# Sixty-six units of the softmax maxima at written-out places between the scores

## The chip, the core and the metric

The kernel runs on one core of a Trainium2 chip. Its time is the device time of one execution in microseconds (us). The kernel before takes 1982.73 us, the median of three runs (1982.4 to 1984.71 us). One more execution was profiled; every row shown here is from that one.

## The reference

The input x has 8 batches of 512 tokens with 256 channels, the context 8 batches of 1601 tokens with 128 channels. The part that matters here is the attention: 16 heads of 16 channels, once causal over the tokens themselves and once over the context, each with its own softmax.

```python
q, k, v = _heads(x @ Wq + bq), _heads(x @ Wk + bk), _heads(x @ Wv + bv)
att = jnp.where(causal, jnp.einsum('bhqd,bhkd->bhqk', q, k) * scale, -jnp.inf)
y = jnp.einsum('bhqk,bhkd->bhqd', jax.nn.softmax(att, axis=-1), v)
qc, kc, vc = _heads(x @ Wcq + bcq), _heads(ctx @ Wck + bck), _heads(ctx @ Wcv + bcv)
attc = jnp.einsum('bhqd,bhkd->bhqk', qc, kc) * scale
y = y + jnp.einsum('bhqk,bhkd->bhqd', jax.nn.softmax(attc, axis=-1), vc)
```

x enters it through a layernorm, the sum y is projected (`@ Wp + bp`) and added to x. A second layernorm and a small recurrent network over the 8 batches (three gates, then a last tanh) follow; the change doesn't touch them.

## The kernel before

The program has three stages: the projections (to about 228 us of the span), the attention (to about 1700 us), and the recurrent part. The change is in the attention.

**Steps and tiles.** One step of the attention is one batch and four of its heads (`G = 4`); there are 32 steps. A step has 17 tiles of keys: tiles 0 to 3 are the 128-key tiles of the causal part, whose scores have 512, 384, 256 and 128 columns (queries), and tiles 4 to 16 are those of the context, with 512 columns each; the last holds 65 keys. Scores lie transposed, keys on partitions, and the maximum of each row of the softmax must therefore be known beforehand. It is computed one step ahead, in a second pass over the scores that is thrown away, and comes into the real scores as two extra rows of the queries (`MAX_ROW`).

**What each engine does for a tile.** TensorE (PE) writes the scores of a tile, one matmul for each head h into PSUM bank h (`scores`, L937). ScalarE (ACT) takes the exponential of each (`exp_tile`, L773). For the causal tiles GpSimd (POOL) zeroes what lies above the diagonal (L634). TensorE multiplies with the values (`products`, L958): eight matmul records, two for each head.

**Places.** TensorE's order in a step is a double loop: for each tile t five places p = 0 to 4. Places 0 to 3 hold the score of tile t + 1 for head p (for t = 16 the score of the next step's tile 0). Place 4 holds the products of tile t - 1 (for t = 0 those of the step before). After each place TensorE issues the maxima units that were dealt to the place numbered 5 t + p, from 0 to 84.

**Maxima units.** A step deals 66 units, in the fixed order `STEP_ORDER`, numbered 0 to 65:

- units 0 to 2 and 4 to 12: the causal maxima of the next step (`smax`, L975), per head one unit with 128 + 384 columns, one with 256 and one with 512;
- unit 3, `CMAX_T`: four small matmuls (L992) that turn the negated context maxima of this step into rows;
- units 13 to 18 and 20 to 61: the context maxima of the next step (`cmax`, L980), 512 keys each;
- unit 19, `SMAX_T`: the same turning (L992) for the next step's causal maxima;
- units 62 to 65 (`crem`, L985): the last 65 keys of each of the four heads, for one tile of queries.

The units share three PSUM banks in turn. Unit n waits (`misc_used`) until what unit n - 3 wrote has been read: by VectorE (DVE), which takes the maximum (L1266 for `smax`, L1277 for `cmax`, L1281 for `crem`), or, for the two turning units, by ScalarE, which copies the rows to SBUF (`copy_maxima`, L784). After the last `crem` VectorE joins the maxima and splits them in two bf16 parts (L1286, L1218, L1220); `CMAX_T` of the following step waits for that. Two small DMAs of the SP queue (L459) then carry the copied rows into the queries, and the first score of tile 4, or of tile 0, waits for them (`maxrow_set`).

**ScalarE's order.** In tile t it takes the four exponentials, then a copy of the accumulated output after tiles 1 and 5 (`copy_output`, L791), then after tile 1 the copy that needs `CMAX_T`, and after tile `SMAX_T_TILE` the copy that needs `SMAX_T`. `SMAX_T_TILE` is the tile in whose places `SMAX_T` was dealt.

**Two waits between TensorE and ScalarE.** A score of tile t + 1 for head h goes into the bank that the exponential of tile t for head h reads, so it waits for that exponential:

```python
if guarded:
    pe.wait_ge(probs_ready, (s * KTILES + t - 1) * G + h + 1)
```

And ScalarE's copy of the turned rows waits for the turning unit before it goes on to the next tile's exponentials:

```python
if t == SMAX_T_TILE and not end:
    copy_maxima(0, s + 1, unit_of(b, g, SMAX_T))
```

**What dealt the units before.** `dealt_units` went through the 85 places with two running sums, TensorE's and VectorE's work by prices for each item, and dealt the next unit as long as VectorE's share of its total was not above TensorE's. VectorE's list (`DVE_ORDER`) holds the units and five pieces of output work between them; it sets VectorE's own order. In the last of the 32 steps only `CMAX_T` is dealt, at place 0.

Of the kernel before, what the change touches and what calls it, by code (L numbers as in the profile page):

```python
# [28 lines left out]
B, T, C = 8, 512, 256  # L29
# [3 lines left out]
P = 128  # L33
# [4 lines left out]
G = 4  # L38
# [11 lines left out]
KTILES = NQ + KT_C  # L50
# [8 lines left out]
BANK = 512  # L59
NFULL = S // BANK  # L60
REM = S - NFULL * BANK
# [7 lines left out]
def block_kernel(nc, x, ctx_t, w_proj, w_ctx, w_p, w_ffn, b_cols, b_rows, out):  # L69
# [8 lines left out]
    with es:  # L78
# [205 lines left out]
        SELF_MAX = [("smax", h, qts) for h in range(G) for qts in ((0, 2), (1,), (3,))]  # L284
        CROSS_MAX = [("cmax", h, qt, c) for h in range(G) for qt in range(NQ) for c in range(NFULL)]
        CROSS_MAX += [("crem", qt) for qt in range(NQ)]
        SMAX_T, CMAX_T = ("smax_t",), ("cmax_t",)
        PRE_UNITS = SELF_MAX + CROSS_MAX[:6] + [SMAX_T] + CROSS_MAX[6:]
        STEP_ORDER = PRE_UNITS[:3] + [CMAX_T] + PRE_UNITS[3:]
        STEP_UNITS = len(STEP_ORDER)  # L290
# [29 lines left out]
        PLACES = G + 1  # L320
# [7 lines left out]
        def tile_of(t):  # L328

            if t < NQ:  # L330
                return False, t, t * P, P
            return True, t - NQ, 0, P if t - NQ < KT_C - 1 else LAST
# [5 lines left out]
        DVE_ORDER = []  # L338
# [1 line left out]
            DVE_ORDER += ([OUTPUT_PIECES[k]] if k in OUTPUT_PIECES else []) + [(k, u)]  # L340


        PE_COLUMN, DVE_COLUMN, DVE_FIXED = 1 / 2.4, 1 / 0.96, 65

        def dve_price(u):
            if u in (SMAX_T, CMAX_T):
                return 0
            widths = {"smax": [(qt + 1) * P for qt in u[-1]] if u[0] == "smax" else [], "cmax": [BANK], "crem": [G * REM]}[u[0]]
            price = sum(w * DVE_COLUMN + DVE_FIXED for w in widths)

            return price + 10 * DVE_FIXED * (u in (SELF_MAX[-1], CROSS_MAX[-1]))

        def pe_price(u):
            widths = {"smax": [(qt + 1) * P for qt in u[-1]] if u[0] == "smax" else [], "cmax": [BANK], "crem": [G * REM],
                      "smax_t": [BANK], "cmax_t": [BANK]}[u[0]]
            return sum(widths) * PE_COLUMN

        def dve_item_price(item):
            if len(item) == 2:
                return dve_price(item[1])  # L360
            return 2 * DVE_FIXED if item[0] == "invert" else T * DVE_COLUMN + DVE_FIXED

        def place_price(t, place):

            _, _, lo, _ = tile_of((t - 1) % KTILES if place == G else (t + 1) % KTILES)
            return (T - lo) * PE_COLUMN * (4 if place == G else 1)

        def dealt_units(last):

            dealt = [[] for _ in range(PLACES * KTILES)]  # L370
            if last:
                dealt[0].append((0, CMAX_T))
                return dealt
            pe_total = sum(place_price(t, p) for t in range(KTILES) for p in range(PLACES)) + sum(map(pe_price, STEP_ORDER))
            dve_total = sum(map(dve_item_price, DVE_ORDER))
            pe, dve, todo = 0.0, 0.0, list(DVE_ORDER)
            for at in range(len(dealt)):
                pe += place_price(*divmod(at, PLACES))
                while todo and (dve / dve_total <= pe / pe_total or at == len(dealt) - 1):
                    item = todo.pop(0)  # L380
                    dve += dve_item_price(item)
                    if len(item) == 2:
                        dealt[at].append(item)
                        pe += pe_price(item[1])
            return dealt

        SMAX_T_TILE = next(n // PLACES for n, units in enumerate(dealt_units(False)) for _, u in units if u == SMAX_T)

        block = es.enter_context(nc.Block())
# [1086 lines left out]
```

## Time and profile before

| | |
|---|---|
| median of three runs | 1982.73 us |
| the profiled execution | 1983.02 us |
| its span, first to last instruction | 1981.3 us |
| TensorE matmuls busy | 1924.1 us (97%) |
| TensorE weight loads busy | 720.5 us (36%) |
| VectorE busy | 1615.9 us (82%) |
| ScalarE busy | 1249.0 us (63%) |
| GpSimd busy | 344.3 us (17%) |

Between the profiled execution's time and its span lie 1.7 us. Busy shares are averages over the three stages. A matmul's row is longer than the time that it keeps TensorE from the next one, because matmuls are pipelined: rows overlap, and a wait shows as a longer distance between two starts before it shows as idle time. In what follows a "distance" is from one start to the next start on the same engine.

### The profile page before, as it was taken

Reading aid. Unit: us, or ns where it says so; the run is one execution under the profiler, and the core shown is the slowest. Engines: PE = TensorE matmul, PEld = TensorE weight load, DVE = VectorE, ACT = ScalarE, POOL = GpSimd, SP = SyncE. Lnnn points to the kernel's source line nnn. Section 1 sums busy time; section 2 is a strip of 40 time slices with the busy share of each in tenths; the row PEclk is TensorE's granted clock in tenths of the full one; section 3 lists DMA queues with packets and bytes.
Section 4 is the critical chain, followed back from the end, with each engine's and each line's share of the span. In section 5 each row is a group of like instructions: output and inputs, shape, how many; then the busy total and the mean of one; then the engine's idle time right before and its main releaser. Section 6 shows DMA issues by size and latency. Waiting matters only on the chain.

```text
span 1981.3 us, 32221 instructions
## 1 busy us (share of the span) xinstructions
PE 1924.1 (97%) x10784; PEld 720.5 (36%) x10784; DVE 1615.9 (82%) x3635; ACT 1249.0 (63%) x2542; POOL 344.3 (17%) x442
## 2 busy tenths in 40 slices
PE   8999999999999999999999999999999999999995
PEld 5666323333333333333333333333333333355552
DVE  6888989999998999999999999989999999333344
ACT  3444157777777777777777777777777777711222
POOL 6666520011101000000000111100010001121110
PEclk9999789999999999999999999999999999999997
DMA  6999842222222222222222222222222210021113
GB/s 228 331 331 341 294 118 65 65 65 65 70 74 76 73 78 81 65 65 65 65 65 65 65 65 74 77 75 75 74 78 65 65 69 16 4 66 32 42 64 85
DMA packets 122165, 189.81 MB, mean 96 GB/s; under 512 B 17441, under 2 KB 91681, under 8 KB 121761
## 3 DMA queue, kind: packets, MB, share of 16 engines
q1 hardware_dynamic: 119712, 184.27, 29.6%
q0 software_dynamic: 1584, 1.57, 0.5%
q10 hardware_dynamic: 720, 2.11, 0.3%
q8 instruction: 80, 1.31, 0.3%
q14 instruction: 69, 0.56, 0.1%
HBM read 117.28 MB, written 65.88 MB: 92 GB/s over the span
## 4 chain that ended last, share of the span: by engine, by line
PE 91%; DVE 6%; ACT 1%; issue 1%; DMA 0%; DVEq 0%; SPq 0%; ACTq 0%
PE ps L958 25%; PE ps L937 21%; PE ps L980 18%; PE ps L1086 4%; PE ps L868 4%; PE ps L1094 4%; PE ps L975 4%; DVE mx_c L1277 3%; PE ps L1016 3%; PE ps L880 2%; PE ps L863 2%; PE ps L883 1%; ACT o_sb L791 1%; DVE ps L1266 1%; PE ps L985 1%
## 5 line engine op out<-in xcount | busy, mean ns | idle before, releaser
L773 ACT ACTIVATE probs<-ps 128x512 f32<-128x512 f32 (+4 forms) x2176 | 1037.6, 571 | 383.4 <-PE ps L937 383.4
L1277 DVE TENSOR_REDUCE mx_c<-ps 128x1 f32<-128x512 f32 x1536 | 957.6, 681 | 103.7 <-PE ps L980 100.3
L980 PE MATMUL ps<-kc_sb,cq_sb 96*128 96x512 bf16 x1536 | 543.2, 391 | 0.6 <-DVE mx_c L1277 0.4
L937 PE MATMUL ps<-cq_sb,kc_sb 98*128 98x512 bf16 (+1 forms) x1664 | 540.5, 379 | 1.1 <-issue 0.9
L958 PE MATMUL ps<-probs,v_sb 128*17 128x512 f32 (+4 forms) x4352 | 531.8, 561 | 2.7 <-issue 0.2
L980 PEld LDWEIGHTS ps<-kc_sb,cq_sb 96*128 96x128 bf16 x1536 | 123.8, 97 | 461.3 <-issue 217.5
L1266 DVE CUSTOM_DVE_ANT_0 ps<-ps,mask_qk 128x128 f32<-128x128 f32 (+3 forms) x512 | 235.5, 521 | 26.3 <-PE ps L975 23.3
L937 PEld LDWEIGHTS ps<-cq_sb,kc_sb 98*128 98x128 bf16 (+1 forms) x1664 | 162.5, 100 | 192.2 <-ACT probs L773 52.0
L634 POOL TENSOR_SCALAR_AFFINE_SELECT probs<-probs 128x512 f32<-128x512 f32 x128 | 81.2, 635 | 823.7 <-ACT probs L773 823.7
L975 PE MATMUL ps<-k_sb,q_sb 96*128 96x128 bf16 (+3 forms) x512 | 129.7, 309 | 15.1 <-DVE mx_s L1266 13.4
L958 PEld LDWEIGHTS ps<-probs,v_sb 128*17 128x17 f32 (+1 forms) x4352 | 72.3, 95 | 177.2 <-ACT probs L773 116.2
L641 POOL TENSOR_TENSOR o_t<-o_t,rec 128x256 f32<-128x256 f32 x64 | 39.7, 620 | 492.8 <-DVE rec L1235 492.8
L937 PE MATMUL ps<-q_sb,k_sb 98*128 98x256 bf16 (+3 forms) x512 | 121.1, 305 | 0.0
L839 ACT ACTIVATE gate<-ps,half_cols 128x512 f32<-128x512 f32 x32 | 22.0, 687 | 153.8 <-PE ps L1094 153.8
L868 PE MATMUL ps<-xt,wproj 128*128 128x512 f32 x192 | 90.3, 592 | 0.8 <-issue 0.8
L1086 PE MATMUL ps<-xt,wffn 128*128 128x512 f32 x192 | 83.8, 593 | 1.2 <-issue 1.2
L1094 PE MATMUL ps<-ct,wffn 128*128 128x512 f32 x192 | 84.9, 592 | 0.0
L975 PEld LDWEIGHTS ps<-k_sb,q_sb 96*128 96x128 bf16 x512 | 41.2, 98 | 115.3 <-issue 52.9
L1306 DVE TENSOR_TENSOR hx_all<-ps,rows 128x512 f32 (+1 forms) x16 | 11.1, 692 | 87.8 <-PE ps L1016 87.8
L1266 DVE DVE_READ_ACCUMULATOR2_ANT mx_s<- 128x1 f32 x512 | 73.0, 142 | 0.0
L745 ACT ACTIVATE kc_st<-ps,cols 128x401 bf16<-128x401 f32 (+1 forms) x64 | 38.1, 599 | 44.8 <-PE ps L863 40.7
L604 POOL TENSOR_TENSOR kc_st<-rest,kc_st 128x401 bf16<-128x401 f32 (+1 forms) x64 | 57.2, 894 | 49.9 <-DVE kc_st L1154 49.9
(96 smaller groups left out, 1429.7 us busy)
## 6 DMA issues: line engine op xcount, KB each, us to landing
kc_sb<-kc_d SPq DMA_DIRECT2D x192, 200.1 KB, 3.1
kc_d<-kc_st SPq DMA_DIRECT2D x16, 1200.8 KB, 6.0
v_d<-v_st SPq DMA_DIRECT2D x8, 2312.0 KB, 11.0
v_sb<-v_d SPq DMA_DIRECT2D x32, 578.0 KB, 4.4
k_sb<-k_d SPq DMA_DIRECT2D x192, 64.0 KB, 2.7
q_sb<-q_d SPq DMA_DIRECT2D x192, 64.0 KB, 2.5
cq_sb<-cq_d SPq DMA_DIRECT2D x192, 64.0 KB, 2.3
ctx_in<-in_ctx_t SPq DMA_DIRECT2D x8, 800.5 KB, 13.0
```

What stands on the lines that cost most here:

```text
L634: nc.gpsimd.affine_select(out=diagonal, in_=diagonal, compare_op=ALU.is_ge, fill=0.0, base=0, pattern=[[0, G], [1, P]], channel_multiplier ...
L773: nc.scalar.activation(buf[0:keys, h, lo:T], ps[0:keys, h, lo:T], ACT.Exp, scale=float(1.0 / np.sqrt(D))).then_inc(probs_ready, 1)
L868: mm = nc.tensor.matmul(ps[:, bank, :], wproj[:, (W_Q, W_K, W_CQ)[which], k, m * P:(m + 1) * P], xt[:, k, :], start=(k == 0), stop=(k == N ...
L937: nc.tensor.matmul(ps[0:keys, h, lo:T], lhs[g][0:ROWS_M, h, j * P:j * P + keys], rhs[g][0:ROWS_M, h, lo:T], start=True, stop=True).then_in ...
L958: mm = nc.tensor.matmul(ps[32 * h:32 * h + DA, ACC_BANK, lo:T], v_sb[g % 2][0:keys, t, h, :], buf[0:keys, h, lo:T], start=first, stop=last ...
L975: mm = nc.tensor.matmul(bank[:, at:at + w], q_sb[ng][0:ROWS, h, qt * P:w], k_sb[ng][0:ROWS, h, 0:w], start=True, stop=True)
L980: mm = nc.tensor.matmul(bank[:, :], cq_sb[ng][0:ROWS, h, qt * P:(qt + 1) * P], kc_sb[ng][0:ROWS, h, c * BANK:(c + 1) * BANK], start=True, ...
L1016: mm = nc.tensor.matmul(bank[:, tt * C:(tt + 1) * C], src_t[:, c, t * P:(t + 1) * P], w[:, c, :], start=(c == 0), stop=(c == NC - 1))
L1086: nc.tensor.matmul(ps[:, m * 3 + k, :], wffn[:, g, c, m * P:(m + 1) * P], xt2[:, c, :], start=(c == 0), stop=False)
L1094: mm = nc.tensor.matmul(ps[:, m * 3 + k, :], wffn[:, U_OFF + g, c, m * P:(m + 1) * P], ct[:, c, :], start=False, stop=(c == NC - 1))
L1266: ins = nc.vector.tensor_tensor_reduce(out=bank[:, at:at + w], in0=bank[:, at:at + w], in1=mask_qk[:, T - w:T], scale=1.0, scalar=MASKED, ...
L1277: nc.vector.tensor_reduce(out=mx_c[:, c, qt * G + h:qt * G + h + 1], in_=bank[:, :], op=ALU.max, axis=AX.X).then_inc(used, 1)
```

## The change

The prices and the running sums go. A table `UNIT_PLACES` gives the place of each of the 66 units. The order of the units, the three banks, what each unit computes, VectorE's list and the last step stay; the instructions of ScalarE, VectorE, GpSimd and SP stand in the same order as before. `SMAX_T` moves from place 30 to place 34, and `SMAX_T_TILE` is 6 in both. Most units move three to five places later, which is up to one tile.

```diff
-        PE_COLUMN, DVE_COLUMN, DVE_FIXED = 1 / 2.4, 1 / 0.96, 65
-
-        def dve_price(u):
...
+        UNIT_PLACES = [2, 3, 4, 5, 7, 9, 9, 10, 15, 16, 17, 20, 22, 25, 26, 26, 31, 32, 34, 34, 34, 35,
...
+        assert len(UNIT_PLACES) == STEP_UNITS
 
         def dealt_units(last):
...
             if last:
                 dealt[0].append((0, CMAX_T))
                 return dealt
-            pe_total = sum(place_price(t, p) for t in range(KTILES) for p in range(PLACES)) + sum(map(pe_price, STEP_ORDER))
-            dve_total = sum(map(dve_item_price, DVE_ORDER))
-            pe, dve, todo = 0.0, 0.0, list(DVE_ORDER)
-            for at in range(len(dealt)):
-                pe += place_price(*divmod(at, PLACES))
-                while todo and (dve / dve_total <= pe / pe_total or at == len(dealt) - 1):
-                    item = todo.pop(0)
-                    dve += dve_item_price(item)
-                    if len(item) == 2:
-                        dealt[at].append(item)
-                        pe += pe_price(item[1])
+            for k, (at, u) in enumerate(zip(UNIT_PLACES, STEP_ORDER)):
+                dealt[at].append((k, u))
             return dealt
```

The changed file is 27 lines shorter, so its lines in the attention read 27 lower than those of before (L937 is L910, L958 is L931, L975 is L948, L980 is L953, L985 is L958, L992 is L965).

**Around `SMAX_T`.** TensorE's order in a step of before, from the last score ahead of tile 4's products to the products of tile 5; L937 are scores, L958 products, L980 `cmax` units, L992 is `SMAX_T`:

```order
L937 MATMUL ps<-cq_sb,kc_sb 128x512
L958 MATMUL ps<-probs,v_sb 17x512 x4
L980 MATMUL ps<-kc_sb,cq_sb 128x512 x2
L937 MATMUL ps<-cq_sb,kc_sb 128x512
L992 MATMUL ps<-ident_b,neg_b 8x128 x4
L937 MATMUL ps<-cq_sb,kc_sb 128x512
L980 MATMUL ps<-kc_sb,cq_sb 128x512
L937 MATMUL ps<-cq_sb,kc_sb 128x512 x2
L980 MATMUL ps<-kc_sb,cq_sb 128x512
L958 MATMUL ps<-probs,v_sb 17x512 x4
```

The four scores between the two products are those of tile 7, and `SMAX_T` stands behind the first of them. The changed kernel, from the products of tile 5 to those of tile 6 (L931 products, L953 `cmax`, L965 `SMAX_T`, L910 scores):

```order
L931 MATMUL ps<-probs,v_sb 17x512 x4
L953 MATMUL ps<-kc_sb,cq_sb 128x512
L965 MATMUL ps<-ident_b,neg_b 8x128 x4
L953 MATMUL ps<-kc_sb,cq_sb 128x512
L910 MATMUL ps<-cq_sb,kc_sb 128x512
L953 MATMUL ps<-kc_sb,cq_sb 128x512
L910 MATMUL ps<-cq_sb,kc_sb 128x512 x3
L953 MATMUL ps<-kc_sb,cq_sb 128x512 x2
L931 MATMUL ps<-probs,v_sb 17x512 x4
```

`SMAX_T` now stands behind the products of tile 5, and the scores that follow it (L910) are those of tile 8: one unit lies between it and the first of them, where before the rest of tile 7's scores, four units and the products of tile 5 did.

**The end of a step.** TensorE's order in tile 16 of before; L937 are the next step's first scores, L985 the `crem` units, L958 the products of tile 15:

```order
L980 MATMUL ps<-kc_sb,cq_sb 128x512 x2
L937 MATMUL ps<-q_sb,k_sb 128x512
L985 MATMUL ps<-kc_sb,cq_sb 128x65 x4
L937 MATMUL ps<-q_sb,k_sb 128x512
L985 MATMUL ps<-kc_sb,cq_sb 128x65 x4
L937 MATMUL ps<-q_sb,k_sb 128x512
L985 MATMUL ps<-kc_sb,cq_sb 128x65 x4
L937 MATMUL ps<-q_sb,k_sb 128x512
L985 MATMUL ps<-kc_sb,cq_sb 128x65 x4
L958 MATMUL ps<-probs,v_sb 17x512 x4
L937 MATMUL ps<-q_sb,k_sb 128x384
```

The same tile in the changed kernel, where L953 are `cmax` units, L958 the `crem` units and L931 the products:

```order
L910 MATMUL ps<-q_sb,k_sb 128x512
L953 MATMUL ps<-kc_sb,cq_sb 128x512
L910 MATMUL ps<-q_sb,k_sb 128x512
L953 MATMUL ps<-kc_sb,cq_sb 128x512
L910 MATMUL ps<-q_sb,k_sb 128x512
L953 MATMUL ps<-kc_sb,cq_sb 128x512
L910 MATMUL ps<-q_sb,k_sb 128x512
L953 MATMUL ps<-kc_sb,cq_sb 128x512
L931 MATMUL ps<-probs,v_sb 17x512 x4
L958 MATMUL ps<-kc_sb,cq_sb 128x65 x16
L910 MATMUL ps<-q_sb,k_sb 128x384 x3
```

The four `crem` units moved from between the scores to one place behind the products, and four `cmax` units took their places.

**Around `CMAX_T`.** TensorE's order in tile 0 of the next step, before, from the products of the step's last tile on (L975 are `smax` units):

```order
L958 MATMUL ps<-probs,v_sb 17x512 x4
L975 MATMUL ps<-k_sb,q_sb 128x512
L992 MATMUL ps<-ident_b,neg_b 8x128 x4
L975 MATMUL ps<-k_sb,q_sb 128x128
L975 MATMUL ps<-k_sb,q_sb 128x384
L975 MATMUL ps<-k_sb,q_sb 128x256
L937 MATMUL ps<-q_sb,k_sb 128x256
```

The same stretch in the changed kernel:

```order
L931 MATMUL ps<-probs,v_sb 17x512 x4
L948 MATMUL ps<-k_sb,q_sb 128x512
L910 MATMUL ps<-q_sb,k_sb 128x256
L965 MATMUL ps<-ident_b,neg_b 8x128 x4
L910 MATMUL ps<-q_sb,k_sb 128x256 x2
L948 MATMUL ps<-k_sb,q_sb 128x128
L948 MATMUL ps<-k_sb,q_sb 128x384
L910 MATMUL ps<-q_sb,k_sb 128x256
```

`CMAX_T` moved behind one more score, and the two units that were queued right behind it moved apart.

## Rows read from the trace of the kernel before

**Rows 1.** One stretch by engine: length, then busy us (instructions), granted clock, DMA share, GB/s.
```profile
400.00:800.00 400.00, 395.28 (x2533) 122.96 (x2532) 362.99 (x821) 299.22 (x628) 39.94 (x62) 1.00 0.25 72
```

**Rows 2.** One line's instructions, 300 to 1691 us: count, duration, first and last start.
```profile
L1286 DVE TENSOR_REDUCE mx_cr<-mx_c x31: 259/261/264, 306.6 to 1690.2; 128x16 f32<-128x64 f32 x31
```

**Rows 3.** Timeline of PE around `SMAX_T`: start us, us, engine line op, count [idle before].
```profile
872.04 0.38 PE L937 MATMUL ps<-cq_sb,kc_sb 98*128 98x512 bf16 x1
872.50 1.05 PE L958 MATMUL ps<-probs,v_sb 128*17 128x512 f32 x8
...
874.24 0.39 PE L992 MATMUL ps<-ident_b,neg_b 128*8 128x128 bf16 x4
874.56 0.39 PE L937 MATMUL ps<-cq_sb,kc_sb 98*128 98x512 bf16 x1
874.78 0.38 PE L980 MATMUL ps<-kc_sb,cq_sb 96*128 96x512 bf16 x1
...
875.44 0.38 PE L980 MATMUL ps<-kc_sb,cq_sb 96*128 96x512 bf16 x1
875.75 1.05 PE L958 MATMUL ps<-probs,v_sb 128*17 128x512 f32 x8
...
877.17 0.60 PE L937 MATMUL ps<-cq_sb,kc_sb 98*128 98x512 bf16 x2
```

**Rows 4.** Timeline of ACT over the same stretch.
```profile
871.77 0.68 ACT L791 ACTIVATE o_sb<-ps 128x512 f32<-128x512 f32 x1
872.25 2.16 ACT L773 ACTIVATE probs<-ps 128x512 f32<-128x512 f32 x4
874.66 0.59 ACT L784 ACTIVATE neg<-ps 8x512 bf16<-8x512 f32 x1 [0.26 <-PE ps L992]
875.16 2.00 ACT L773 ACTIVATE probs<-ps 128x512 f32<-128x512 f32 x4
```

**Rows 5.** Timeline of PE in tile 16, the end of a step.
```profile
857.60 0.38 PE L937 MATMUL ps<-q_sb,k_sb 98*128 98x512 bf16 x1
857.99 0.30 PE L985 MATMUL ps<-kc_sb,cq_sb 96*128 96x65 bf16 x4
858.13 0.38 PE L937 MATMUL ps<-q_sb,k_sb 98*128 98x512 bf16 x1
858.59 0.29 PE L985 MATMUL ps<-kc_sb,cq_sb 96*128 96x65 bf16 x4
...
860.14 0.34 PE L937 MATMUL ps<-q_sb,k_sb 98*128 98x384 bf16 x1
```

**Rows 6.** Timeline of DVE, from the last context maxima to the next step's first.
```profile
845.37 5.56 DVE L1277 TENSOR_REDUCE mx_c<-ps 128x1 f32<-128x512 f32 x9 [0.35 <-PE ps L980]
...
858.45 1.43 DVE L1281 TENSOR_REDUCE mx_c<-ps 128x4 f32<-128x260 f32 x4
...
860.89 0.30 DVE L1266 CUSTOM_DVE_ANT_0 ps<-ps,mask_qk 128x128 f32<-128x128 f32 x1
...
861.62 0.14 DVE L1266 DVE_READ_ACCUMULATOR2_ANT mx_s<- 128x1 f32 x1
```

**Rows 7.** Timeline of PE behind `CMAX_T`.
```profile
862.54 0.39 PE L992 MATMUL ps<-ident_b,neg_b 128*8 128x128 bf16 x4
862.86 0.39 PE L975 MATMUL ps<-k_sb,q_sb 96*128 96x128 bf16 x2
863.61 0.28 PE L975 MATMUL ps<-k_sb,q_sb 96*128 96x256 bf16 x1 [0.36 <-DVE mx_s L1266]
```

**Rows 8.** Timeline of PE in one tile of the context stretch.
```profile
834.33 0.38 PE L937 MATMUL ps<-cq_sb,kc_sb 98*128 98x512 bf16 x1
834.62 0.39 PE L980 MATMUL ps<-kc_sb,cq_sb 96*128 96x512 bf16 x1
```

**Rows 9.** Timeline of ACT and PE in the last step: the maxima's way.
```profile
1693.80 0.57 ACT L784 ACTIVATE neg<-ps 8x512 bf16<-8x512 f32 x1
...
1696.78 1.02 PE L937 MATMUL ps<-cq_sb,kc_sb 98*128 98x512 bf16 x4 [0.30 <-issue]
```

## The prediction on record

> **What bounds the kernel now.** I read three views: the busy time of a stretch, to see which engines are near their limit; then the timelines of TensorE, ScalarE and VectorE side by side for one step, to see who waits where; then the last step, where hardly any units stand and a wait that is hidden elsewhere shows.
>
> A step takes 46.12 us: thirty distances of the same line, from 306.6 to 1690.2 us [rows 2]. In 400 us TensorE is busy 395.3, VectorE 363.0, ScalarE 299.2, at the full granted clock of 1.00, which is the 2.4 GHz level [rows 1]. Per step that is VectorE 41.9 us busy and 4.3 us idle. TensorE's 99% is not proof that it never waits, since its rows overlap; its distances are. A score or a context unit of 512 columns holds it for 0.22 us (874.56 to 874.78), 0.31 if products follow (875.44 to 875.75), `SMAX_T` for 0.32 (874.24 to 874.56), and from 875.75 to 877.17 lie one tile's products and two units, so the products take 1.42 - 0.44 = 0.98 [rows 3]. Almost every start in a step stands at these distances. The exceptions are the waits, and they are few:
>
> - 0.15 us before tile 4's products (0.46 where 0.31 is due, 872.04 to 872.50), which need ScalarE's copy that ends at 871.77 + 0.68 = 872.45 [rows 3, 4];
> - 0.17 and 0.24 us behind two scores of tile 16, 0.39 and 0.46 us before the next `crem` where 0.22 is due [rows 5];
> - 0.53 us behind `CMAX_T`: the second of the units that begin at 862.86 (its start is some 0.06 later, 128 columns) and its own 0.16 for 384 columns end at 863.08, but the next starts at 863.61, released by VectorE [rows 7];
> - in the context stretch 0.07 where a score is followed after 0.29 instead of 0.22 [rows 8]; there are three of that size and one of 0.02 in a step, 0.25 in all.
>
> Together 0.15 + 0.41 + 0.53 + 0.25 = 1.34 us. So TensorE's own work is 46.12 - 1.34 = 44.78 us a step, and no order of the same instructions can go below that. The most that a better dealing could win is 31 x 1.34 = 42 us (31 of the 32 steps deal units).
>
> **The change, part by part.** No instruction is added or removed; TensorE's order alone changes. I walk through a step with the distances above and ask at each wait whether it is met.
>
> *Context stretch (tiles 6 to 15).* VectorE takes 0.62 us for a unit (nine in 5.56) [rows 6]. A unit needs the bank of the one three earlier, free about 0.07 after VectorE is done with it. In a tile with four units (2.82 us of TensorE) VectorE works 2.48, with five (3.04) 3.10; tiles 12 and 14 have five, with four on both sides, and the products give VectorE time to catch up. Following units 36 to 61, each bank is free before its place, closest at the fourth unit of a tile (free at 1.51 us after the tile's first score, due at 1.53). The 0.25 us go. If one of them stays in each tile of five it is 0.1 back.
>
> *Tile 16.* Count from its first score. Scores and four `cmax` alternate to 1.53, the products begin at 1.84 and the `crem` at 2.82. VectorE begins with the unit ahead of the tile at 0.2, and five units of 0.62 take it to 3.3. The first two `crem` go through; the third, due at 3.08, needs the bank of the last `cmax`, 3.3 + 0.07: 0.30 wait. The fourth needs the first `crem` read, 0.36 of VectorE's time (1.43 for four): 3.74 instead of 3.51, 0.23. Sum 0.53 against 0.41 today. The same walk for today's order gives 0.11 and 0.27 where the trace has 0.17 and 0.24, so I trust it to about 0.1.
>
> *`CMAX_T`.* The four `crem` are read at 4.75. From the end of the last to the first `smax` VectorE needs 1.01 (858.45 + 1.43 to 860.89), and that two-part unit is done 0.87 later (861.62 + 0.14) [rows 6]: 6.63. `CMAX_T`, now one unit further on, waits for exactly this bank: 6.70. TensorE leaves the last `crem` at 3.74 + 0.13 = 3.87 and would be there at 3.87 + 2.40 (today's 860.14 to 862.54, the same scores, units and products) [rows 5, 7] + 0.12 for the additional score of 256 columns = 6.39. Wait 0.31. Today's 0.53 there goes, since no four units stand in one place.
>
> *The maxima's way to tile 4.* Each us that `CMAX_T` is late is late for the first score of tile 4. In the last step that way is bare: the copy ends at 1694.37, the score starts at 1696.78, 2.41 us later, after an idle 0.30 [rows 9]. `CMAX_T` to the copy's start takes 0.42 and the copy 0.59 [rows 3, 4], so the score may start 3.42 after `CMAX_T`. TensorE's work between them in the new order comes to some 3.6. Just hidden; I take 0, at worst 0.3 a step.
>
> *Tile 4's products.* More units now lie between the scores of tile 4 and these products (1.5 us instead of 1.1), so ScalarE's eight exponentials and its copy are done some 0.3 ahead. The 0.15 goes.
>
> *`SMAX_T`.* This decides. ScalarE goes through exponentials of tile 6, copy of the turned rows, exponentials of tile 7, in that order, and today already stands 0.26 us idle before that copy [rows 4]. After `SMAX_T` starts on TensorE it takes 0.42 to the copy's start (874.24 to 874.66), 0.50 to the first exponential (875.16), 0.56 for it (four in 2.00 at distances of 0.48) and 0.05 until TensorE goes on (872.45 to 872.50): 1.53 us until the first score of tile 8 may start. Today that score comes 2.93 us after `SMAX_T` (877.17), 1.40 to spare. In the new order only one unit lies between: 0.32 + 0.22 = 0.54. TensorE waits 0.99. Scores 2 to 4 of the tile then need exponentials that come every 0.48: a unit and a score cover 0.44 of the first, a score 0.22 of each of the others, so 0.04 + 0.26 + 0.26 more. Sum 1.55 us a step. Bounds: 0.99 if only the first wait counts, 1.75 if the copy is waited for whole and the exponential takes 0.1 longer, as in the queued rows (2.16 for four). VectorE has nothing to do in that time, but with 4.3 us idle a step it doesn't become late by it.
>
> *Sum.* New waits 0.53 + 0.31 + 1.55 = 2.39, old waits 1.34: 1.05 us a step, 31 steps: 32.6. In the last step `CMAX_T` at place 0 meets VectorE's chain about 1 us later than today. So 33.6 us on the profiled execution's 1983.02 us (span 1981.3 and 1.7 around it; 0.3 above the median of the runs): 2016.6, and I say 2017.
>
> **A rule weighed against the trace.** TensorE's starts stand at their shortest distances through the context stretch [rows 3], VectorE is idle until a unit comes from TensorE [rows 6], and so TensorE paces it. The Trainium skill (Perfetto Trace Analysis, Identifying the Most-Contended Engine) asks to judge TensorE by the busy share of its weight loads and not by its matmuls, and takes the engine of the highest occupancy as the one to work on. By this rule the engine here is VectorE, and a steadier supply to it, one unit a place, would be a gain; the third rival below is worked out from rows for that case.
>
> **Rivals.**
>
> 1. *The waits at `SMAX_T` are hidden.* Then 2.39 - 1.55 - 1.34 = -0.50 a step, -15.5 + 1: 1968 us, faster. For it: ScalarE has idle time in each tile of this stretch. Against: that idle time lies after its exponentials, and the copy stands ahead of the exponentials that the score needs. It would need the score to be covered by 1 us of other work, and one unit is 0.22.
> 2. *The maxima's way decides as well.* If the copy or its DMAs come 0.5 us later than in the last step, TensorE waits at tile 4 for 0.3: 9 us more, 2026. For it: only 0.2 to spare, and SP has its loads queued next. Against: the 2.41 already hold the whole way.
> 3. *VectorE sets the pace.* Then its idle 4.3 us shrink; TensorE's 44.78 still hold, so at best -42 us: 1941. Against: TensorE's distances.
> 4. *Waits only change place*, TensorE's work being the same: 1983. It needs the new waits to add up to the old 1.34.
>
> **How the numbers follow.** My forecast 0.80, rival 2 0.08, rival 1 0.05, rival 3 0.03, rival 4 0.04. The forecast's own range: `SMAX_T` between 0.99 and 1.75 (-17 to +6 us), the walk at tile 16 and `CMAX_T` 0.1 each way for two places (6 us), an old wait of up to 0.25 that stays (8 us). Rivals 1, 3 and 4 lie below it, and half of my error would be a stall that I have overlooked, above. I give 1996 to 2036. 0.2% (4 us) is about what a measurement of this kernel tells from no change: faster 0.08, same 0.04, slower 0.88.
>
> **What the profile after would show.** ScalarE idle before the copy L757 of `SMAX_T`, about 2 us instead of 0.26; the first score of tile 8 about 1.5 us after `SMAX_T`, the next three at 0.48; a step of about 47.2 us between two of the joins L1259; VectorE's longest idle time of a step there. The short waits of the context stretch gone; in tile 16 none between the scores, and about 0.5 us among the `crem`. I am wrong if the score follows `SMAX_T` after 0.6 us, if a step is below 46, or if the largest new wait stands at tile 4's first score.

## The result: 1.8% slower, and the profile after

The changed kernel takes 2020.0 us (median of four runs, 2014.34 to 2022.76), the kernel before, on the same chip, 1982.57 (1982.12 to 1984.71). The ratio is 1.0184, with a 95% interval of 1.0171 to 1.0196. The prediction was 2017 us, range 1996 to 2036. The size of the result is as forecast, but one term of the sum was wrong (`CMAX_T`) and TensorE's clock was not in it; these two errors nearly cancel. The profiled execution took 2021.88 us with a span of 2020.2, 38.9 us more than the span before.

Lines of the changed kernel that the rows below name as well: ScalarE's exponentials L746 and its copy of the turned rows L757; on VectorE the maxima L1239 (`smax`), L1250 (`cmax`) and L1254 (`crem`), the join of the context maxima L1259 and their split L1191; GpSimd's `affine_select` L607; on SP's queue the loads L418 and the DMAs of the maxima's rows L432.

The first lines of the page (engine busy us, share of the span) and the stretch that answers [rows 1]:

```profile
PE 1941.3 (96%) x10784; PEld 727.5 (36%) x10784; DVE 1620.7 (80%) x3635; ACT 1250.8 (62%) x2542; POOL 344.4 (17%) x442
400.00:800.00 400.00, 390.01 (x2495) 122.67 (x2487) 355.98 (x810) 291.36 (x613) 39.98 (x62) 0.99 0.24 69
```

All engines do the same work in more time: TensorE loses 5.3 us of busy time in these 400 us and nearly 40 of its instructions, and the others fall with it. The granted clock of the stretch is 0.99 instead of 1.00, which nothing in the prediction provided for.

The joins L1259 mark the steps, as L1286 does in [rows 2]. The first step of the kernel before; then, of the changed kernel, the first step, a step of the usual length and the one that follows it:

```profile
257.42:306.56 49.14, 48.34 (x287) 15.25 (x285) 40.91 (x91) 35.88 (x75) 3.16 (x5) 0.92 0.32 91
256.86:311.62 54.76, 50.92 (x293) 15.83 (x292) 41.30 (x91) 36.58 (x77) 3.80 (x6) 0.91 0.28 80
452.14:498.97 46.83, 45.71 (x294) 14.42 (x292) 42.05 (x94) 34.36 (x74) 4.51 (x7) 1.00 0.24 68
498.97:547.38 48.41, 47.29 (x294) 14.52 (x292) 42.04 (x95) 34.48 (x74) 4.51 (x7) 0.96 0.23 66
```

24 of the 30 steps between joins take about 46.84 us, where the kernel before took 46.12; nearly all of the difference is waits, as counted below. Six take 48.4 to 48.9, at a granted clock of 0.96 to 0.97. The 38.9 us of span come out as 30 x 0.725 = 21.8 from the waits of every step, some 10.2 from those six steps, 5.6 from the first step (54.76 instead of 49.14), 2.0 behind the last join, and 0.6 less ahead of the first.

**`SMAX_T`.** TensorE's timeline there, which answers [rows 3], and ScalarE's, which answers [rows 4]:

```profile
843.16 1.05 PE L931 MATMUL ps<-probs,v_sb 128*17 128x512 f32 x8
...
844.46 0.39 PE L965 MATMUL ps<-ident_b,neg_b 128*8 128x128 bf16 x4
844.78 0.39 PE L953 MATMUL ps<-kc_sb,cq_sb 96*128 96x512 bf16 x1
846.00 0.39 PE L910 MATMUL ps<-cq_sb,kc_sb 98*128 98x512 bf16 x1 [0.83 <-ACT probs L746]
846.23 0.38 PE L953 MATMUL ps<-kc_sb,cq_sb 96*128 96x512 bf16 x1
846.48 1.35 PE L910 MATMUL ps<-cq_sb,kc_sb 98*128 98x512 bf16 x3
```

```profile
840.38 2.11 ACT L746 ACTIVATE probs<-ps 128x512 f32<-128x512 f32 x4
844.88 0.59 ACT L757 ACTIVATE neg<-ps 8x512 bf16<-8x512 f32 x1 [2.39 <-PE ps L965]
845.38 3.91 ACT L746 ACTIVATE probs<-ps 128x512 f32<-128x512 f32 x8
```

ScalarE is done with tile 6 at 842.49 and idles for 2.39 us before the copy, although TensorE has issued all of tile 7's scores ahead of the products at 843.16. The copy starts 0.42 us after `SMAX_T`, the exponentials 0.50 later, and the first score of tile 8 comes 1.54 us after `SMAX_T` (844.46 to 846.00). The row shows 0.83 idle; the distance from the unit before it is 1.22 where 0.22 is due, so the wait is 1.00. The following scores lose 0.03, 0.26 and 0.26 (three scores from 846.48 last until 847.66). The wait stands in every step, here by what the engine waited for (us in total, times, longest):

```profile
PE ps L910 <- ACT probs L746: 25.8, 31, 0.8
```

**The end of a step and `CMAX_T`**, which answer [rows 5, 7]:

```profile
874.20 1.05 PE L931 MATMUL ps<-probs,v_sb 128*17 128x512 f32 x8
875.18 1.12 PE L958 MATMUL ps<-kc_sb,cq_sb 96*128 96x65 bf16 x16
876.14 0.65 PE L910 MATMUL ps<-q_sb,k_sb 98*128 98x384 bf16 x3
...
878.20 0.39 PE L948 MATMUL ps<-k_sb,q_sb 96*128 96x512 bf16 x1
878.43 0.27 PE L910 MATMUL ps<-q_sb,k_sb 98*128 98x256 bf16 x1
878.63 0.39 PE L965 MATMUL ps<-ident_b,neg_b 128*8 128x128 bf16 x4
```

Two of the `crem` units wait, 0.23 and 0.20 us by the starts of their single matmuls. These waits lie inside the row at 875.18: 0.96 us pass to the next start, where the 16 matmuls take 0.53 without a wait. `CMAX_T` at 878.63 follows the score of 256 columns after 0.20, which is what that score and the change to another operand take: no wait.

Counted over a whole step by distances, the waits are 2.01 us now: 1.56 at `SMAX_T`, 0.43 at the `crem`, 0.02 in the context stretch. Before they were 1.34. The 0.67 between them are the longer step, up to 0.06 of waits too small to tell from a distance.

### The profile page after: what moved, and what is told of

The parts are those of the page before. It is cut to its first block, busy times and chain, and to the rows that moved or that the text cites. A ratio compares the mean times of both kernels' runs of the same rounds, so it can differ in the third digit from the quotient of the medians.

```text
span 2020.2 us, 32221 instructions
## 1 busy us (share of the span) xinstructions
PE 1941.3 (96%) x10784; PEld 727.5 (36%) x10784; DVE 1620.7 (80%) x3635; ACT 1250.8 (62%) x2542; POOL 344.4 (17%) x442
## 4 chain that ended last, share of the span: by engine, by line
PE 87%; DVE 7%; ACT 3%; issue 2%; DMA 0%; DVEq 0%; SPq 0%; ACTq 0%
PE ps L931 23%; PE ps L910 20%; PE ps L953 16%; DVE mx_c L1250 6%; PE ps L1059 4%; PE ps L841 4%; PE ps L1067 4%; PE ps L948 4%; PE ps L989 3%; ACT probs L746 3%; PE ps L853 2%; PE ps L836 2%; PE ps L856 1%; PE ps L965 1%; PE ps L958 1%
## 5 line engine op out<-in xcount | busy, mean ns | idle before, releaser
L746 ACT ACTIVATE probs<-ps 128x512 f32<-128x512 f32 (+4 forms) x2176 | 1040.7, 561 | 349.8 <-PE ps L910 349.2
L1250 DVE TENSOR_REDUCE mx_c<-ps 128x1 f32<-128x512 f32 x1536 | 966.0, 682 | 131.5 <-PE ps L953 128.8
L910 PE MATMUL ps<-cq_sb,kc_sb 98*128 98x512 bf16 (+1 forms) x1664 | 577.1, 382 | 34.2 <-ACT probs L746 25.8
L953 PE MATMUL ps<-kc_sb,cq_sb 96*128 96x512 bf16 x1536 | 571.9, 393 | 0.7 <-DVE mx_c L1250 0.4
L931 PE MATMUL ps<-probs,v_sb 128*17 128x512 f32 (+4 forms) x4352 | 539.5, 568 | 0.0
L953 PEld LDWEIGHTS ps<-kc_sb,cq_sb 96*128 96x128 bf16 x1536 | 149.8, 98 | 438.8 <-DVE mx_c L1250 168.5
L1239 DVE CUSTOM_DVE_ANT_0 ps<-ps,mask_qk 128x128 f32<-128x128 f32 (+3 forms) x512 | 239.8, 515 | 30.7 <-PE ps L948 26.2
L910 PEld LDWEIGHTS ps<-cq_sb,kc_sb 98*128 98x128 bf16 (+1 forms) x1664 | 159.9, 100 | 285.6 <-ACT probs L746 154.4
L607 POOL TENSOR_SCALAR_AFFINE_SELECT probs<-probs 128x512 f32<-128x512 f32 x128 | 81.3, 635 | 752.3 <-ACT probs L746 752.3
L931 PEld LDWEIGHTS ps<-probs,v_sb 128*17 128x17 f32 (+1 forms) x4352 | 72.5, 95 | 192.8 <-ACT probs L746 99.1
L948 PE MATMUL ps<-k_sb,q_sb 96*128 96x128 bf16 (+3 forms) x512 | 126.8, 307 | 4.2 <-DVE mx_s L1239 2.5
L910 PE MATMUL ps<-q_sb,k_sb 98*128 98x256 bf16 (+3 forms) x512 | 129.3, 306 | 0.0
L757 ACT ACTIVATE neg<-ps 8x512 bf16<-8x512 f32 x64 | 37.6, 587 | 92.0 <-PE ps L965 88.5
L948 PEld LDWEIGHTS ps<-k_sb,q_sb 96*128 96x128 bf16 x512 | 46.2, 98 | 82.8 <-issue 52.8
L1239 DVE DVE_READ_ACCUMULATOR2_ANT mx_s<- 128x1 f32 x512 | 72.1, 141 | 0.0
L1137 DVE TENSOR_TENSOR v_st<-ps,rows 128x256 f32<-128x256 f32 (+1 forms) x136 | 50.9, 412 | 19.5 <-PE ps L856 10.4
```

The lines of the kernel that those rows point to most:

```text
L607: nc.gpsimd.affine_select(out=diagonal, in_=diagonal, compare_op=ALU.is_ge, fill=0.0, base=0, pattern=[[0, G], [1, P]], channel_multiplier ...
L746: nc.scalar.activation(buf[0:keys, h, lo:T], ps[0:keys, h, lo:T], ACT.Exp, scale=float(1.0 / np.sqrt(D))).then_inc(probs_ready, 1)
L910: nc.tensor.matmul(ps[0:keys, h, lo:T], lhs[g][0:ROWS_M, h, j * P:j * P + keys], rhs[g][0:ROWS_M, h, lo:T], start=True, stop=True).then_in ...
L931: mm = nc.tensor.matmul(ps[32 * h:32 * h + DA, ACC_BANK, lo:T], v_sb[g % 2][0:keys, t, h, :], buf[0:keys, h, lo:T], start=first, stop=last ...
L948: mm = nc.tensor.matmul(bank[:, at:at + w], q_sb[ng][0:ROWS, h, qt * P:w], k_sb[ng][0:ROWS, h, 0:w], start=True, stop=True)
L953: mm = nc.tensor.matmul(bank[:, :], cq_sb[ng][0:ROWS, h, qt * P:(qt + 1) * P], kc_sb[ng][0:ROWS, h, c * BANK:(c + 1) * BANK], start=True, ...
```

## Experiments

All of them ran beside the kernel before (1982.76 us for experiments 1 to 4, 1982.92 for 5 to 7), to which the ratios refer. Where a step's length is given, it is the distance of two joins.

**1. ScalarE's copy behind tile 7's exponentials.** The changed kernel, with the order of the units as it is and one condition of ScalarE's order changed:

```diff
-                        if t == SMAX_T_TILE and not end:
+                        if t == SMAX_T_TILE + 1 and not end:
                             copy_maxima(0, s + 1, unit_of(b, g, SMAX_T))
```

> The changed kernel, with ScalarE's copy of the SMAX_T rows taken after tile 7's exponentials instead of after tile 6's; TensorE's order is untouched. Theory A (ScalarE's order makes the wait: the copy stands ahead of the exponentials that tile 8's scores need): the four waits at tile 8's scores, 1.00 + 0.03 + 0.26 + 0.26 = 1.55 us, go; a step falls from 46.84 to about 45.3 us, the stretches of granted clock 0.96 go with the waits, and the time is about 1962 us, below the kernel before. Theory B (the units as a whole stand too late, VectorE is short of work and TensorE waits for it): TensorE's order and VectorE's are the same, so the step stays at 46.8 and the time at about 2015 to 2022 us.

Measured: 1965.65 us (1964.92 to 1966.32), ratio to the kernel before 0.9914 [0.9897, 0.993]. 54 us of the changed kernel's time go. The first step and a later one, and ScalarE around the copy:

```profile
257.98:308.05 50.07, 48.91 (x293) 15.67 (x292) 40.99 (x92) 36.49 (x77) 3.81 (x6) 0.93 0.30 88
762.96:808.44 45.48, 45.37 (x294) 14.42 (x292) 41.85 (x95) 34.68 (x74) 4.52 (x7) 1.00 0.24 71
```

```profile
823.17 0.59 ACT L757 ACTIVATE neg<-ps 8x512 bf16<-8x512 f32 x1 [0.43 <-PE ps L965]
823.77 2.06 ACT L746 ACTIVATE probs<-ps 128x512 f32<-128x512 f32 x4
```

The step falls by 1.37 us and not by the whole 1.55, since two waits of 0.10 come in at `cmax` units behind `SMAX_T`. No step between joins runs below a clock of 1.00. Of the 55.7 us of span the thirty steps give 50.2 (41 by their usual length, the rest by the six slow ones) and the first step 4.7. So the table is the better order of the two: the loss is in one copy that stands ahead of work which TensorE waits for.

**2. Two units in front of the products instead of behind them.** The changed kernel with units 18 and 19 (`SMAX_T`) at place 33, the last place ahead of the products of tile 5:

```diff
-        UNIT_PLACES = [2, 3, 4, 5, 7, 9, 9, 10, 15, 16, 17, 20, 22, 25, 26, 26, 31, 32, 34, 34, 34, 35,
+        UNIT_PLACES = [2, 3, 4, 5, 7, 9, 9, 10, 15, 16, 17, 20, 22, 25, 26, 26, 31, 32, 33, 33, 34, 35,
```

> The changed kernel, with units 18 and 19 (the second is SMAX_T) at place 33 instead of 34, ahead of tile 5's products instead of behind them; every other unit stays late. Theory A: between SMAX_T and tile 8's first score lie then 0.32 + 0.09 + 0.98 + 0.22 = 1.6 us of work where 1.53 are needed, so the wait is covered and only about 0.5 at the later scores may stay; a step of 45.3 to 45.8 us, about 1962 to 1978 us. Theory B: one unit's place changes little, 46.8 us a step and above 2010 us.

Measured: 1974.03 us (1971.31 to 1975.72), ratio 0.9953 [0.9936, 0.9969]; a step:

```profile
767.17:812.92 45.75, 45.47 (x294) 14.41 (x292) 41.85 (x95) 34.47 (x74) 4.52 (x7) 1.00 0.24 70
```

The first score of tile 8 now waits 0.15 instead of 1.00: the products, 0.98 us, lie between `SMAX_T` and the score, which again starts 1.54 us after `SMAX_T` (826.14 to 827.68). The other three wait for exponentials at their 0.48 as before (0.03, 0.26, 0.26). So the term has two parts, a first wait that work can cover and three that come with the pace of the exponentials, and both have the size that the prediction's walk gave them. Of the 1.09 us by which the step falls 0.85 are the first wait; the rest lies in shorter distances where `SMAX_T` and the products now follow each other. Two entries of the table, moved by one place, turn 1.8% slower into 0.5% faster.

**3. The wait filled with work.** The changed kernel with the unit between `SMAX_T` and the score (unit 20) multiplied five times into the same bank, which adds four matmuls, 0.88 us, in the place of the wait:

```diff
-                    mm = nc.tensor.matmul(bank[:, :], cq_sb[ng][0:ROWS, h, qt * P:(qt + 1) * P],
-                                          kc_sb[ng][0:ROWS, h, c * BANK:(c + 1) * BANK], start=True, stop=True)
+                    for _ in range(5 if kind == CROSS_MAX[6] else 1):
+                        mm = nc.tensor.matmul(bank[:, :], cq_sb[ng][0:ROWS, h, qt * P:(qt + 1) * P],
+                                              kc_sb[ng][0:ROWS, h, c * BANK:(c + 1) * BANK], start=True, stop=True)
```

> The changed kernel, with unit 20's matmul, the one between SMAX_T and tile 8's first score, written five times with the same operands: 4 x 0.22 = 0.88 us more work on TensorE in each step, which computes nothing new. Theory A: that work falls into the wait of 1.00 us and costs nothing, a step stays at 46.84 us. On the clock: if TensorE's idle time there is what lets it fall to 1.2 GHz in six of the steps, the granted clock of those steps is 1.00 now and the time falls by about 10 us, to 2010 us. If the falls have nothing to do with the wait they stay, 2014 to 2022 us. If TensorE's work sets the pace there (theory B), 0.88 x 31 = 27 us are added: 2047 us.

Measured: 2008.99 us (2008.21 to 2009.88), ratio 1.0134 [1.0117, 1.015]: 11 us less than the changed kernel, with more work. The first step and a later one:

```profile
259.85:309.41 49.56, 48.57 (x297) 15.67 (x296) 41.04 (x91) 36.29 (x77) 3.81 (x6) 0.97 0.28 82
824.75:871.58 46.83, 46.55 (x298) 14.72 (x296) 42.05 (x95) 34.47 (x74) 4.53 (x7) 1.00 0.23 68
```

The usual step is as long as in the changed kernel (46.83), so the added matmuls lie in time that was lost. But all steps between joins are at 1.00 now; the longest is 47.37. Nor is that one execution's chance: the mean clock of the four executions is 0.982 to 0.984, of the changed kernel's four 0.976 to 0.980. So the wait costs twice: by itself, and by the clock after it. This is how one of the six falls looks in the changed kernel, in stretches of 3 us (the column before the last two is the granted clock), with TensorE's rows in it:

```profile
514.00:517.00 3.00, 2.01 (x6) 0.59 (x7) 1.96 (x4) 3.00 (x7) 0.00 (x0) 0.88 0.50 153
517.00:520.00 3.00, 3.00 (x12) 0.39 (x11) 1.30 (x3) 1.11 (x3) 0.00 (x0) 0.55 0.49 139
520.00:523.00 3.00, 3.00 (x18) 0.93 (x17) 2.71 (x5) 2.06 (x4) 0.00 (x0) 1.00 0.77 238
```

```profile
514.82 0.39 PE L910 MATMUL ps<-cq_sb,kc_sb 98*128 98x512 bf16 x1 [0.83 <-ACT probs L746]
...
515.30 1.56 PE L910 MATMUL ps<-cq_sb,kc_sb 98*128 98x512 bf16 x3
...
517.64 1.91 PE L931 MATMUL ps<-probs,v_sb 128*17 128x512 f32 x8
```

Behind the wait TensorE goes from 2.4 to 1.2 GHz: eight products take 1.91 us instead of 1.05. All six falls follow the wait at an `SMAX_T`, none stands elsewhere in these steps, and a seventh lies in the first step (below). Why these and not all 31 waits bring a fall is open.

**4. The table up to unit 15, the old places from there.** It keeps the new head of the step (with `CMAX_T`) and the old `SMAX_T` and end.

```diff
+        UNIT_PLACES = [2, 3, 4, 5, 7, 9, 9, 10, 15, 16, 17, 20, 22, 25, 26, 26, 27, 29, 29, 30, 31, 33,
+                       34, 34, 36, 37, 39, 39, 40, 41, 44, 45, 47, 49, 49, 50, 51, 53, 54, 54, 56, 57, 59, 59,
+                       60, 62, 63, 64, 64, 66, 68, 69, 69, 70, 72, 74, 74, 74, 76, 78, 79, 79, 80, 81, 82, 83]
```

> The new places for units 0 to 15 (causal maxima, CMAX_T and the first three context units) and the places of before for all others, SMAX_T back at place 30. Theory A: SMAX_T's wait isn't there, the old waits of 0.53 behind CMAX_T and 0.15 at tile 4's products go, those of tile 16 (0.41) and of the context stretch (0.25) stay; unit 16 now follows unit 15 by one place and may wait up to 0.35 for its bank. A step of 45.4 to 45.8 us, 1961 to 1974 us. Theory B: units 0 to 15 stand late as in the changed kernel, so most of its loss stays, above 2000 us.

Measured: 1978.94 us (1976.29 to 1980.13), ratio 0.998 [0.997, 0.9989]; a step 45.95. That is a miss: less was won than expected. A wait that was not in the sum:

```profile
824.08 0.38 PE L910 MATMUL ps<-cq_sb,kc_sb 98*128 98x512 bf16 x1
824.80 0.39 PE L953 MATMUL ps<-kc_sb,cq_sb 96*128 96x512 bf16 x1 [0.34 <-DVE mx_c L1250]
```

0.72 where 0.22 is due, 0.50 us in every step. The new head deals its `cmax` later, the old places take the next ones up early, and where the two meet, four `cmax` stand close together (units 13 to 16, at places 25, 26, 26 and 27); unit 16 waits until VectorE has read unit 13. So the 0.53 us behind `CMAX_T` were won and lost again two tiles later. This part of the table can't be taken alone.

**5. The later copy in the kernel before.** The edit of experiment 1, in the old order of units.

> The kernel before with ScalarE's copy of the turned rows issued behind the exponentials of tile 7 instead of those of tile 6. Theory A (the changed kernel pays because its written order leaves one unit between SMAX_T and tile 8's scores; the place of the copy alone is worth nothing): in the order of before the first score of tile 8 had 1.40 us to spare, so nothing waits and nothing is won: step 46.1 us, 1982 to 1984 us. Rival (the copy in the midst of the exponentials costs ScalarE time that the rest of the step pays for, so moving it is a gain by itself): a step shorter by 0.3 us or more, 1973 us or less.

Measured: 1992.17 us (1991.16 to 1993.23), ratio 1.0044 [1.0028, 1.0061]; a step 46.43 instead of 46.11. A miss for both theories: slower. ScalarE's copy and the unit that waits for it, and the line on this wait (us in total, times, longest):

```profile
834.18 0.57 ACT L784 ACTIVATE neg<-ps 8x512 bf16<-8x512 f32 x1
834.81 0.60 PE L980 MATMUL ps<-kc_sb,cq_sb 96*128 96x512 bf16 x2 [0.26 <-ACT neg L784]
PE ps L980 <- ACT neg L784: 7.9, 31, 0.3
```

I had counted the scores alone. `SMAX_T` also holds one of the units' three banks until the copy has read it. In the old order, where `SMAX_T` stands four places earlier, the third unit after it is due at 834.49 and starts at 834.81, just behind the copy's end at 834.75: 0.32 us late. 0.32 x 31 = 10 us, which is close to the 9 measured. So the later copy is no gain by itself: each of the two orders of units needs its own place for the copy, and the change moved `SMAX_T` behind the products of tile 5 without moving the copy.

**6. GpSimd out of the way of VectorE's chain.** The kernel before, with GpSimd's `affine_select` on tile 0 held back until VectorE has the two parts of the maxima:

```diff
                     pool.sem_inc(cut_allowed, 1)
+                    if t == 0:
+                        pool.wait_ge(neg_ready, (b * HG + g) * 2 + 2)
```

> The kernel before, with GpSimd's affine_select on tile 0 held back until VectorE has the negated context maxima. Theory (the tensor_scalar of 128x16 takes 0.41 us in the kernel before because GpSimd's affine_select runs beside it, and 0.17 where nothing does): its mean falls to 0.17 to 0.18 us, and the way from VectorE's last context maximum to its first score maximum from 1.01 to about 0.75 us. Rival (it takes longer for what it reads or for its place in VectorE's row): 0.41 and 1.01 stay. The time of the kernel: by both about 1983 us, since the 0.53 us behind CMAX_T come from four units in one place; up to 0.25 us a step (8 us) less if that wait hangs on this chain as well.

Measured (a single execution): 1983.07 us, the step 46.11. VectorE's and GpSimd's rows, first of the kernel before, then of this one (its lines are 2 higher):

```profile
859.91 0.26 DVE L1286 TENSOR_REDUCE mx_cr<-mx_c 128x16 f32<-128x64 f32 x1
860.21 0.43 DVE L1218 TENSOR_SCALAR neg_b<-mx_cr 128x16 bf16<-128x16 f32 x1
859.97 0.64 POOL L634 TENSOR_SCALAR_AFFINE_SELECT probs<-probs 128x512 f32<-128x512 f32 x1 [20.97 <-ACT probs L773]
```

```profile
860.37 0.26 DVE L1288 TENSOR_REDUCE mx_cr<-mx_c 128x16 f32<-128x64 f32 x1
860.66 0.17 DVE L1220 TENSOR_SCALAR neg_b<-mx_cr 128x16 bf16<-128x16 f32 x1
861.35 0.30 DVE L1268 CUSTOM_DVE_ANT_0 ps<-ps,mask_qk 128x128 f32<-128x128 f32 x1 [0.31 <-PE ps L977]
861.12 0.63 POOL L636 TENSOR_SCALAR_AFFINE_SELECT probs<-probs 128x512 f32<-128x512 f32 x1 [21.64 <-DVE neg_b L1222]
```

Without GpSimd beside it the operation takes 0.17 us instead of 0.43, the same as its twin for the causal maxima, so the theory on its duration holds. The way to the first `smax` does not shorten, another miss in part: VectorE stands idle for the 0.31 that it gained, since TensorE delivers that `smax` 1.02 us after the last `crem` anyway. In the kernel before, two things ended at one time, and the trace showed one.

**7. The later copy, and the first step's loads behind the rows.** Experiment 1, with the loads for the third item issued behind the two DMAs that carry the maxima into the queries of the first:

```diff
                     max_rows(1, g, unit_of(b, g, CMAX_T, end))
-                    if not head:
-
+                    if head:
+                        load_qk(2, 2)
+                    else:
                         sp.wait_ge(pv_done, s * KTILES)
...
             max_rows(0, 0, unit_of(-1, 0, SMAX_T))
-            load_qk(2, 2)
             batch_b(0, True, False)
```

> The changed kernel with ScalarE's copy behind tile 7's exponentials, and in the first step the loads for the third item issued behind the DMAs that bring the maxima's rows instead of ahead of them. Theory (the first step is long because those rows queue behind the loads on SP, and TensorE waits 2.5 us for them at tile 4's first score): first step 50.1 to about 47.5 us, the others at 45.5, 1962 to 1964 us. Rival (the rows are late for another reason, or the loads come late for the second step): first step 50 us or a longer second one, 1965 to 1967 us.

Measured: 1961.94 us (1960.5 to 1963.39), ratio 0.9891 [0.9875, 0.9908], the fastest of all: 21 us below the kernel before. The first step and a later one:

```profile
258.04:307.34 49.30, 49.00 (x293) 15.72 (x292) 40.96 (x92) 36.49 (x77) 3.81 (x6) 0.92 0.40 111
762.21:807.67 45.46, 45.35 (x294) 14.42 (x292) 41.84 (x94) 34.67 (x74) 4.53 (x7) 1.00 0.23 71
```

The wait for the rows is gone from the first step, but that is 0.8 us and not the 2.5 expected: in experiment 1 TensorE waited 0.9 there, not the 2.5 of the changed kernel. The rest of the first step's length over the others is its clock of 0.92, which this edit leaves. The 3.7 us between the medians of experiments 1 and 7 are more than the edit explains: of the 2.8 us between the two spans 0.8 lie in the first step, 0.3 in the other steps and 1.8 behind the last join, which the edit doesn't touch. There `CMAX_T` waits 1.34 us in experiment 1 and 1.35 in experiment 7, but behind the wait the clock falls to 1.2 GHz in the one and stays at 1.00 in the other: the first score of tile 4 comes 8.33 and 6.32 us behind the last join. The mean clocks of their four executions (0.982 to 0.983 and 0.984 to 0.985) go the same way. How the edit could bring this about is open, so what is shown to be its own is the 0.8.

## Why the prediction was right in size, and where its steps missed

- **`SMAX_T`, 1.55 us a step: right.** 1.56 measured, and each part of it: 1.54 us from `SMAX_T` to the score (1.53 said), ScalarE idle 2.39 us before its copy (about 2 said), then 0.03, 0.26, 0.26. VectorE's two long idle times of a step lie there too (0.67 and 0.74 us). Experiments 1 and 2 take the term away whole and in part, and the time follows. It was taken from distances in a trace in which nothing waited there, by adding up the way from one engine to the other and back.
- **The old waits, 1.34: right.** The 0.53 behind `CMAX_T`, the 0.15 at tile 4's products and those of the context stretch are gone but for 0.02; those of tile 16 gave way to the `crem`.
- **The `crem`, 0.30 and 0.23: right within its margin**, 0.23 and 0.20.
- **`CMAX_T`, 0.31: wrong; it is 0.** The step that failed is the row that I took for VectorE's way from the last `crem` to the first `smax`, 1.01 us [rows 6]. I took it as fixed. It held an operation stretched by GpSimd, and the change moved that neighbour away. In the changed kernel the way is 0.70:

```profile
828.69 1.43 DVE L1254 TENSOR_REDUCE mx_c<-ps 128x4 f32<-128x260 f32 x4
830.15 0.26 DVE L1259 TENSOR_REDUCE mx_cr<-mx_c 128x16 f32<-128x64 f32 x1
830.45 0.17 DVE L1191 TENSOR_SCALAR neg_b<-mx_cr 128x16 bf16<-128x16 f32 x1
...
830.82 0.30 DVE L1239 CUSTOM_DVE_ANT_0 ps<-ps,mask_qk 128x128 f32<-128x128 f32 x1
...
828.20 0.64 POOL L607 TENSOR_SCALAR_AFFINE_SELECT probs<-probs 128x512 f32<-128x512 f32 x1 [18.67 <-ACT probs L746]
```

  GpSimd's row ends at 828.84, before the join begins at 830.15. The 0.31 is just the difference, and `crem` 0.10 shorter than said accounts for the rest: 0.67 to 0.73 us a step in place of 1.05, 10 us less over the steps than forecast. A step of about 47.2 us was forecast and one of 46.84 came.
- **The clock: not in the sum.** I reckoned every wait at its own length, at the granted clock of 1.00. Six steps lost 1.6 to 2.1 us more by a lower clock behind the wait, 10.2 us. Experiment 3 shows that the wait brings it: with work in its place no step between joins has a fall.
- **The first step: taken for a step like the others, 1.05 us longer; it is 5.6 longer.** TensorE waits there 2.45 us for the rows of the maxima at tile 4's first score, in the kernel before 0.63. Their DMAs stand behind a row of loads on SP's queue, and SP issues a load every 0.64 us:

```profile
266.87 0.41 PE L910 MATMUL ps<-cq_sb,kc_sb 98*128 98x512 bf16 x1 [2.45 <-issue]
263.69 0.59 SPq L418 DMA_DIRECT2D cq_sb<-cq_d  x1
264.33 1.32 SPq L432 DMA_DIRECT2D cq_sb<-neg  x2
```

  They are issued no later than before (264.33 against 265.45), but TensorE comes to this place earlier: the score starts at 266.87, before at 268.00. In experiment 3, with the same table, the step starts 3.0 us later and the wait is 0.43. The larger part of the 5.6 us is the clock. From tile 4's first score to the next join the first step takes 44.75 us where a usual step of the changed kernel takes 41.58 (before, both take 38.57). In these 3.2 us TensorE is at 1.2 GHz twice, behind the wait for the rows and behind the wait at this step's `SMAX_T`, which starts at 277.51. Two stretches of 3 us show it (the clock before the last two columns):

```profile
269.00:272.00 3.00, 3.00 (x24) 0.79 (x22) 1.77 (x9) 1.97 (x5) 0.00 (x0) 0.75 0.53 143
281.00:284.00 3.00, 3.00 (x12) 0.38 (x11) 1.29 (x2) 1.34 (x3) 0.00 (x0) 0.50 0.70 159
```

  Rival 2 (the maxima's way decides at tile 4) named this place. It holds in the first step and, with 0.42 us, in one later one (the score at 882.73); in all others the way is hidden, as said.
- **The last step**: about 1 us said, 2.0 us measured behind the last join. `CMAX_T` there waits 1.35 us instead of 0.52 (the row at 1727.93 against 1691.28), and the rows behind it are at 1.2 GHz (0.57 us for the four turning matmuls instead of 0.38). What costs is the clock: in experiment 7 the same wait of 1.35 us stands there, the clock stays at 1.00, and the first score of tile 4 comes 6.32 us behind the last join instead of 8.39.

So 33.6 us were forecast and 38.9 came: 10 less from the waits of the steps, 10 more from the clock of six steps, 5 more from the first and the last step, where the clock has the larger part. That the first two cancel is luck, and the forecast of about 2017 owes its closeness to it.

Rival 1 (the waits at `SMAX_T` are hidden) priced its case at 1968 us; experiment 1, which makes that case, has 1965.65, though the rival's sum still held the 0.31 at `CMAX_T` that did not come. Rival 3, in which VectorE sets the pace, was to show its idle time shrinking: in experiment 7's step of 45.46 VectorE is busy for 41.84, so it has 3.6 us left, and TensorE is still first. Its weight loads are busy for 14.4 us of that step. The Trainium skill (Perfetto Trace Analysis, Identifying the Most-Contended Engine) judges TensorE by the share of its weight loads, beside the share of peak arithmetic that the kernel reaches; by the weight loads alone TensorE would stand at 32%, behind VectorE (92%) and ScalarE (76%). Here the trace disagrees: the step is 0.7 us longer than the 44.78 that TensorE's own distances come to in the prediction, so these distances, not the loads, are near their floor.

## What to carry to other kernels

When an order of one engine's work is changed, look first for the instructions on other engines that are tied to a moved one by a wait, and walk the way there and back in durations of the trace: here one copy on ScalarE, left where it was, was worth 54 us, more than the table's own gain. A duration read from a row holds only with its neighbours, so ask who else ran at that time before it is carried into another order. And a wait on TensorE is to be priced together with the clock that may fall behind it, for which the trace before shows nothing when it has no such wait.

## What the runs showed of the hardware that was not expected

**VectorE's small `tensor_scalar` beside GpSimd.** 128x16, f32 to bf16: 0.17 us in the changed kernel and in experiment 6, 0.43 in the kernel before, where it began at 860.21 while GpSimd's `affine_select` ran from 859.97 to 860.61. It ended 0.03 after that, and so it does in 29 of the 32 steps. In two others it began 0.05 and 0.06 us ahead of GpSimd (537.41 and 952.70) and took 0.17 and 0.18; there the operation behind it (L1220) took 0.50 and 0.51 instead of 0.18, again to about 0.03 after GpSimd's end. So of these two operations the one that begins while GpSimd is at work is stretched. Experiment 6 changes only GpSimd's time and gets 0.17. The Trainium skill (SBUF — State Buffer, Who interferes with whom) says that VectorE and GpSimd share a pair of ports, that the one which comes first holds it for its whole instruction, and that `tensor_scalar` is among the operations that can use that pair; the ends of these rows agree with a block until GpSimd is done.

**The clock behind a short wait.** TensorE's wait of 1.00 us at `SMAX_T`, with 0.55 more at the scores behind it, was followed by a stretch at 1.2 GHz in seven of 31 steps; six of them are 1.6 to 2.1 us longer than the others for it (0.42 of the 2.1 is the wait for the rows at 882.73). In the runs without the wait of 1.00 us (experiments 1, 2, 3 and 7) every step between joins is at 1.00, and the longest are 46.04, 46.03, 47.37 and 45.80 us. Other waits show the same: the clock fell behind the 2.45 us for the rows in the first step (2.40 in experiment 2), and behind `CMAX_T`'s 1.34 to 1.35 us in the last step of the changed kernel and of experiments 1, 2 and 3, but not of experiment 7. So a wait of this size can bring a fall and need not.
